# One kernel, four moves: normalization order, an exponential's place, load order, and the split of the last sum

**Profiler page.** How to read it: one execution, slowest core, us unless ns; L and a number is a source line. 1 busy time by engine, 2 the same in 40 slices (tenths; PEclk the granted TensorE clock), 3 DMA queues, 4 the chain that set the end, 5 groups by cost and what they waited for, 6 DMA issues and landing times.

```text
span 1352.7 us, 21523 instructions
## 1 busy us (share of the span) xinstructions
PE 1039.6 (77%) x4513; PEld 704.8 (52%) x4513; DVE 810.5 (60%) x2604; ACT 792.8 (59%) x1934; POOL 758.3 (56%) x811
## 2 busy tenths in 40 slices
PE   1486898658988898677766674899999999996308
PEld 0254565427677676343433342856666566665307
DVE  6999989497877777787787776401020312104455
ACT  4478999925776676699998892333332433323014
POOL 2140000356777777777777772077777777777420
PEclk9897888858777877789899987599999999998559
DMA  4020000224565554333333337012112121113912
GB/s 136 8 93 3 0 0 0 93 78 160 173 195 174 172 191 157 105 104 105 105 105 105 105 102 162 11 25 73 41 41 50 46 57 40 40 41 94 402 43 95
DMA packets 73334, 126.13 MB, mean 93 GB/s; under 512 B 20700, under 2 KB 51234, under 8 KB 73298
## 3 DMA queue, kind: packets, MB, share of 16 engines
q0 software_dynamic: 31728, 64.95, 18.1%
q1 hardware_dynamic: 38428, 57.60, 12.5%
q10 hardware_dynamic: 3142, 3.20, 0.7%
HBM read 102.19 MB, written 23.49 MB: 93 GB/s over the span
## 4 chain that ended last, share of the span: by engine, by line
PE 46%; DVE 18%; DMA 18%; issue 7%; ACT 5%; POOL 4%; DVEq 1%; ACTq 1%; SPq 0%; POOLq 0%
DMA big_m<-h_rows,region 17%; PE bank L1075 13%; PE bank L1084 13%; PE bank L1010 10%; POOL big_m L554 2%; PE bank L1139 2%; PE bank L1039 2%; DVE big_w L1177 2%; POOL big_m L580 2%; PE bank L951 1%; PE bank L973 1%; ACT big_m L696 1%; ACT big_g L723 1%; DVE big_g L1421 1%; PE bank L899 1%
## 5 line engine op out<-in xcount | busy, mean ns | idle before, releaser
L554 POOL DMA_INDIRECT big_m<-h_rows,region x440 | 422.0, 959 | 295.6 <-issue 210.3
L1010 PE MATMUL bank<-big_m 128*128 128x256 f32 x880 | 328.4, 496 | 126.1 <-DMA big_m<-h_rows,region 91.9
L568 POOL DMA_INDIRECT big_g<-gat_rows,src_sorted x281 | 278.7, 992 | 144.3 <-issue 85.3
L1010 PEld LDWEIGHTS bank<-big_m 128*128 128x128 f32 x880 | 185.0, 239 | 243.6 <-issue 102.2
L1372 DVE TENSOR_TENSOR xs<-xs,bank 128x256 f32 x440 | 183.4, 417 | 122.8 <-PE bank L1010 98.0
L1084 PE MATMUL bank<-big_w,big_h 128*128 128x256 f32 x800 | 185.2, 379 | 0.6 <-ACT big_y L795 0.6
L1075 PE MATMUL bank<-big_t,big_w 128*128 (+1 forms) x448 | 177.2, 551 | 0.7 <-DVEq L1528 0.7
L1084 PEld LDWEIGHTS bank<-big_w,big_h 128*128 128x128 f32 x800 | 145.6, 190 | 34.4 <-issue 9.6
L1075 PEld LDWEIGHTS bank<-big_t,big_w 128*128 128x128 f32 x448 | 79.7, 192 | 87.4 <-issue 83.6
L786 ACT ACTIVATE big_h<-bank,b_sb 128x512 f32<-128x512 f32 (+1 forms) x112 | 71.1, 641 | 89.0 <-PE bank L1075 87.8
L795 ACT ACTIVATE big_y<-bank 128x256 f32<-128x256 f32 x100 | 38.3, 383 | 141.5 <-PE bank L1086 141.5
(11 more groups left out here) (374 smaller groups left out, 1529.3 us busy)
## 6 DMA issues: line engine op xcount, KB each, us to landing
big_t<-gat_key_rows SPq DMA_DIRECT2D x24, 768.0 KB, 4.7
expert_rows<-big_y SPq DMA_DIRECT2D x24, 512.0 KB, 2.9
big_m<-h_rows,region POOLq DMA_INDIRECT x440
big_g<-gat_rows,src_sorted POOLq DMA_INDIRECT x281, 2.4
big_w<-in_L_ffn_W SPq DMA_DIRECT2D x8, 512.0 KB, 7.4
big_g<-expert_rows SPq DMA_DIRECT2D x7, 512.0 KB, 15.7
h_rows<-big_y SPq DMA_DIRECT2D x25, 128.0 KB, 1.7
xs<-in_x ACTq DMA_DIRECT2D x1, 3072.0 KB
```

The source lines that it names most:

```text
L554: pool.indirect_dma_start(rows[:, k % slots, :], None, table, bass.IndirectOffsetOnAxis(ap=numbers[:, k:k + 1], axis=0)).then_inc(landed[k ...
L568: pool.indirect_dma_start(GT[:, k, :], None, gat_dram, bass.IndirectOffsetOnAxis(ap=src_sorted[:, k:k + 1], axis=0)).then_inc(gat_in[sum(k ...
L1010: nc.tensor.matmul(agg_bank(u), S1[:, u, :], msgs[:, u, :], start=True, stop=True).then_inc(S["slots_free"], 1)
```

**Old kernel.**

| what | value |
|---|---|
| time, median of 3 runs | 1355.33 us (1353.17 to 1356.04) |
| profiled execution, its own time | 1354.53 us |
| profiled execution, span | 1352.7 us |
| mean granted TensorE clock | 0.853 of full speed |
| busy PE / DVE / ACT / POOL | 1039.6 / 810.5 / 792.8 / 758.3 us |
| second normalization, end of last gathered sum to the last turned tile | 831 to 873 us |
| experts | 880 to 1239 us |
| last sum over experts | 1318 to 1347 us |

**Task.**

```python
x = x + _L0_gnn_ref(_layernorm(x), W, bias, src, dst, edge_weight)      # x: 3125 x 256, 53125 edges
x = x + _L0_ffn_ref(_layernorm(x)[None], W_gat, ..., edge_index)[0]

# inside _L0_ffn_ref
h = (x_flat @ W_gat).reshape(M, HEADS, NUM_EXPERTS)          # 4 heads, 4 experts
e = leaky_relu(a_src[src] + a_dst[dst])                      # 32768 edges and one loop per node
alpha = softmax of e over the edges of one dst
agg = segment_sum(h[src] * alpha) + b_gat
scores = _layernorm(agg, gamma, beta).reshape(M, HEADS, NUM_EXPERTS).mean(1)
g = softmax over the top 2 experts, 0 for the others
out = sum over e of g[e] * (gelu(x @ W1[e] + b1[e]) @ W2[e] + b2[e])    # hidden 512
```

**Change tried.**

- In the second normalization TensorE runs 20 products of 512 columns that nobody reads before the first tile, and 20 more after the eighth. VectorE takes the second part's statistics between the copies of the first part's turned tiles, and copies the projected rows into the table in place of ScalarE, two tiles behind.
- The exponential of the fifth block (75 columns) is issued inside the last 128-node expert block, after the hidden layer of its third expert.
- Of the expert-row loads that had been issued together after the gather's end, 6 stay there and 8 wait until the sums are stored.
- The last sum is split 9 tiles to TensorE and 16 to VectorE (12 and 13 before).

```diff
--- before.py
+++ after.py
@@ -112,7 +112,7 @@
     COLS = 1 + HEADS + CH + HEADS
     FIRST_AT = 40
     Y_EARLY, Y_GT, DIAGS = 1, 7, 4
-    PE_TILES = [t for t in range(1, NT, 2)]
+    PE_TILES = [t for t in range(NT) if t * 9 // NT != (t + 1) * 9 // NT]
     DVE_TILES = [t for t in range(NT) if t not in PE_TILES]
     B2_ROWS = 68
     T5 = 5
@@ -364,7 +364,8 @@
             return bank[(0, 1, 4, 5)[n % 4]][:, 0:D]
 
         LN_PARTS = (range(0, 8), range(8, NT))
-        TAKE_LAG = 6
+        TAKE_LAG = 2
+        WARM = 20
 
         def agg_bank(u):
             return bank[(0, 1, 4, 5)[u % AGG]][:, 0:D]
@@ -373,7 +374,7 @@
         names = """ld_src ld_dst ld_wt ld_x ld_w ld_keys ld_ffw pads_set consts dve_step pool_step
             counts_ready counts_mm ends_ready ends_mm geq_ready geq_mm rank_rows rank_mm
             sums_a squares_a scale_a var_a std_a xn_ready_a xn_T_a xnT_copied_a proj_mm_a proj_taken_a
-            var_b std_b scale_b xn_ready_b xn_T_b proj_mm_b proj_taken_b xT_done
+            var_b std_b scale_b xn_ready_b xn_T_b warm_mm proj_mm_b proj_taken_b xT_done
             hots_ready hots_used group_copied group_T_mm group_T_copied ogc_ready moved_mm
             edges_ready onehot_ready slots_free act_squares act_relu act_onehot_ready agg_free
             bias_added ranks_done keys_ready tile_hots_ready
@@ -471,11 +472,11 @@
                 sp.wait_ge(y_stored[s], 16 * (EX // 2) * (NBLK + 1))
             sp.wait_ge(S["down_mm"], 2 * TB + EX * (NBLK * TB + 1))
             sp.wait_ge(gat_in[len(ENDS) - 1], 16 * (ENDS[-1] - ENDS[-2]))
-            for t in range(Y_EARLY, Y_EARLY + 14):
+            for t in range(Y_EARLY, Y_EARLY + 6):
                 load_y(t)
             sp.wait_ge(S["sums_sent"], 16 * len(ENDS))
             sp.wait_ge(S["cols_T"], 1)
-            for t in range(Y_EARLY + 14, Y_EARLY + 14 + Y_GT):
+            for t in range(Y_EARLY + 6, Y_EARLY + 14 + Y_GT):
                 load_y(t)
             sp.wait_ge(S["carried"], 1)
             for t in range(Y_EARLY + 14 + Y_GT, NT):
@@ -635,22 +636,12 @@
                 nc.scalar.activation(xn[:, t % T5, :], xs[:, t, :], ACT.Identity, scale=rstd[:, 3, t:t + 1],
                                      bias=mv[:, t, 0:1]).then_inc(S["xn_ready_b"], 1)
 
-            def take(t):
-                act.wait_ge(S["proj_mm_b"], t + 1)
-                nc.scalar.activation(GT[:, t, :], projected_b(t), ACT.Copy).then_inc(S["proj_taken_b"], 1)
-
-            taken = 0
             for n, tiles in enumerate(LN_PARTS):
                 act.wait_ge(S["var_b"], n + 1)
                 nc.scalar.activation(rstd[:, 1, tiles[0]:tiles[-1] + 1], rstd[:, 0, tiles[0]:tiles[-1] + 1], ACT.Sqrt).then_inc(S["std_b"], 1)
                 act.wait_ge(S["scale_b"], n + 1)
                 for t in tiles:
                     apply(t)
-                    while n and taken <= t - TAKE_LAG:
-                        take(taken)
-                        taken += 1
-            for t in range(taken, NT):
-                take(t)
 
         @block.scalar
         def _(act):
@@ -820,8 +811,10 @@
                     hidden(P, e, (NBLK * EX + e) * KH, all_before - TB if e == 0 else all_before + e - 1)
                 if e:
                     rows(1, e - 1, all_before + e - 1, (NBLK * (EX // 2) + (e - 1) // 2) * 16)
-
-            for k in range(NBLK - 2, len(ENDS)):
+                if e == 2:
+                    exponentials(NBLK - 1, ex_e[:, :, 0:ENDS[NBLK - 2] - ENDS[NBLK - 3]])
+
+            for k in range(NBLK - 1, len(ENDS)):
                 exponentials(k + 1, ex_e[:, :, 0:ENDS[k] - ENDS[k - 1]])
             exponentials(len(ENDS) + 1, x_exp)
             for n, tiles in enumerate((range(0, 20), range(20, NT))):
@@ -899,7 +892,17 @@
                     last = nc.tensor.matmul(projected_b(t), xT[:, k, t * P:(t + 1) * P], wgat_sb[:, k, :], start=(k == 0), stop=(k == KD - 1))
                 last.then_inc(S["proj_mm_b"], 1)
 
+            def unread_products(nth):
+                for n in range(WARM):
+                    last = nc.tensor.matmul(bank[7][:, 0:512], ident_h[:, :], iota16[:, :], start=True, stop=True)
+                last.then_inc(S["warm_mm"], 1)
+                pe.wait_ge(S["warm_mm"], nth)
+
+            unread_products(1)
             for t in range(NT + 2):
+                if t == len(LN_PARTS[0]):
+                    pe.wait_ge(S["proj_taken_b"], 4)
+                    unread_products(2)
                 if t < NT:
                     transpose(t)
                 if t > 1:
@@ -1495,19 +1498,44 @@
             dve.nop().then_inc(S["perm_taken"], 1)
 
 
-            for n, tiles in enumerate(LN_PARTS):
+            def gather_stats(t):
+                steps.mark(V.bn_stats(stats[:, t, :], xs[:, t, :]))
+
+            def scale_part(n):
+                tiles = LN_PARTS[n]
                 part_of = slice(tiles[0], tiles[-1] + 1)
-                for t in tiles:
-                    steps.mark(V.bn_stats(stats[:, t, :], xs[:, t, :]))
                 steps.wait()
                 for t in tiles:
                     steps.mark(V.bn_aggr(mv[:, t, :], stats[:, t, :]))
                 steps.wait()
                 inverse_deviation(rstd[:, :, part_of], mv[:, part_of, 1], "b", n + 1)
                 V.scalar_tensor_tensor(mv[:, part_of, 0], mv[:, part_of, 0], -1.0, rstd[:, 3, part_of], ALU.mult, ALU.mult).then_inc(S["scale_b"], 1)
-            for t in range(NT):
+
+            def copy_turned(t):
                 dve.wait_ge(S["xn_T_b"], t + 1)
                 V.tensor_copy(xT[:, :, t * P:(t + 1) * P], turned_b(t).rearrange("p (k n) -> p k n", k=KD)).then_inc(S["xT_done"], 1)
+
+            def take(t):
+                dve.wait_ge(S["proj_mm_b"], t + 1)
+                V.tensor_copy(GT[:, t, :], projected_b(t)).then_inc(S["proj_taken_b"], 1)
+
+            early, late = LN_PARTS
+            for t in early:
+                gather_stats(t)
+            scale_part(0)
+            for i, t in enumerate(early):
+                for s in late[i * len(late) // len(early):(i + 1) * len(late) // len(early)]:
+                    gather_stats(s)
+                if t < len(early) - 2:
+                    copy_turned(t)
+                if TAKE_LAG <= t < len(early) - 2:
+                    take(t - TAKE_LAG)
+            scale_part(1)
+            for t in range(len(early) - 2, NT):
+                copy_turned(t)
+                take(t - TAKE_LAG)
+            for t in range(NT - TAKE_LAG, NT):
+                take(t)
 
 
             for t in range(NT):
```

**Predicted.** The prediction took three serial stretches, each bounded by something else, so gains add: 7 (second normalization) + 2.5 + 2.5 (end of the experts, last store) + 5 (last sum) = 17 us, so 1338 us, range 1331 to 1347 us.

**Effect.** Run time went down by 1.1%.

The changed kernel took 1341.51 us, median of 4 runs (1336.72 to 1342.32), against 1355.06 us (1353.17 to 1356.04): ratio 0.9894, 95% interval 0.9872 to 0.9916. The profiled execution took 1340.79 us. First the page of the changed kernel: its span, the busy times, and the chain that ended last by engine.

A forecast was written before the change was run, and what follows sets the result against it.

The forecast's parts named there:

- Second normalization: TensorE sets the pace at 1.17 us a tile, half clock; 17 tiles remain after the second part's statistics; gain counted 7 us.
- a case with the clock held: Second normalization: unread products hold full clock, a tile costs about 0.65 us, bounded by VectorE's two copies; 10 us earlier.
- one with the clock fallen: Second normalization: the clock falls again despite the unread products; 1.5 to 5 us of gain remain.
- The reason given for doubt: Second normalization: the narrow products had kept TensorE busy for 14 us at 0.50 without raising the clock.
- That the experts would move by as much as the table: After the second normalization: the table and the gather following it move by as much as the experts do.
- End of the experts: Fifth exponential moved up frees VectorE about 7 us sooner, only about 2.5 us gained; last store about 2.5 us less.
- The last store: Last store of sums, 6.09 us beside the row loads; with six loads ahead of it, about 2.5 us less.
- Last sum: End of span: TensorE's three tiles less bring it to 1341 us, VectorE with 16 ends at 1342.6; gain 5 us.
- The way to the other side: Half-clock products (some 8.5 us each) delay tiles, clock falls anyway, deferred loads land late: 1359 us; chance of slower 0.03.

**Why the prediction was right in its total, and not in every term.**

The forecast was 1338 us within 1331 to 1347 us, as the sum of 7 us in the second normalization, 5 us at the end of the experts and 5 us in the last sum. Measured were 1341.51 us. That the total came so near is in part luck: one term was 3.9 us too small, another 4.8 us too large. The main cause of the gain is TensorE's clock in the second normalization. The 20 unread products (512 columns each, their result never read) that end where the second part's tiles begin let those run at full clock, 0.62 us a tile instead of 1.17. Without the products the changed kernel took 1351.07 us (ratio to the kernel before 0.9958 instead of 0.9894, so 8.7 us of the gain gone). The kernel before with nothing added but such products, 20 and then 36, took 1345.52 us (0.9929, 9.6 us faster).

- **Second normalization, counted as 7 us: right mechanism, too small.** From the gathered indices to the table's store took 43.6 us before and 32.8 us after, 10.9 us less by the unrounded times. The sum averaged a case with the clock held (10 us) and one with the clock fallen (1.5 to 5 us). The clock was held: 0.62 us a tile, where 0.65 was forecast, and what set it was TensorE, busy without a break, and not VectorE's two copies as forecast (VectorE was busy 5.06 of 6.00 us). The reason given for doubt, that this stream kept TensorE busy at 0.50 without raising the clock, is true at half clock and says nothing about full clock. The stream doesn't raise the clock, but it holds it: 1.00 from 855 to 866 us after the products. In the kernel before with such products, 20 and then 36, the stage took 31.0 us, so no gain of the overlapped statistics and VectorE's copies shows once the clock is held. Without products they save 3.1 us (40.5 instead of 43.6 us).
- **That the experts would move by as much as the table: wrong.** The first gather moved 8.7 us (880.53 to 871.82), TensorE's first expert product only 6.5 us (880.47 to 873.97). The experts wait for 7.4 us of other work of VectorE. Before, that began with VectorE's last turned tile at 873.0 us, 2.2 us before ScalarE completed the table; now VectorE copies the table's rows itself and begins it at 866.6 us, when the table is complete. TensorE's clock was then 0.50 for the first 6.2 us of the experts, against 3.5 us before. So the experts ended late against the gathers. With the fifth exponential put back behind them, the sixth block of gathered rows began 373.0 us after the first gather, against 369.9 us before, and the experts' last product ended 362.2 us after it, against 358.7 us before.
- **End of the experts, counted as 2.5 + 2.5 us: the step that failed.** First gather to gates took 435.9 us before and 435.7 us after. The forecast had the early exponential start the sixth block 2.5 us sooner against the gathers, and saw no price in what VectorE would then run beside them. The sixth block began 369.8 us after the first gather, against 369.9 us before and 373.0 us with the exponential put back: the 3.2 us that the move gave only made up for the late experts. The early exponential put VectorE's 20 scans, 6.36 us, beside the last gather, whose issue took 5.02 instead of about 0.94 us; with the exponential put back it took 0.94 us again. Earlier blocks show the same in the kernel before: with scans from 1056.76 to 1061.74 us, the gather issued at 1058.95 us took 3.60 us. The Trainium skill, "SBUF — State Buffer", section "Who interferes with whom", says that a VectorE instruction with two SBUF inputs contends with a GpSimd instruction that reads SBUF. By that rule the scans, which read two arrays, stall the gather, which reads its indices; the trace agrees in the gather that waits, but the one issued 0.76 us into the 6.36 us of scans took only 1.09 us.
- **The last store, counted as 2.5 us sooner: wrong.** It took 6.09 us both times. Stores of 2.2 MB and 0.9 MB stood ahead of it on its own queue, and six loads (3 MB) are enough to keep all transfers busy until it lands: DMA share 1.0 from 1248 to 1256 us. With no loads ahead it took 2.21 us; then the late loads slowed the last gather of node sums from 2.25 to 5.29 us and the time was 1340.29 us. With the exponential put back it took 2.21 us too (1340.36 us), and with both the exponential and 14 loads as before 5.38 us (1342.93 us). With six loads and the early exponential the store took 6.09, 5.62 (tiles split 12 and 13), 7.56 (second group of products only) and 7.91 us (no products); with 14 loads and the late one 6.09 us before, 5.83 and 5.91 us with products added there, and the 5.38 us. So fewer loads alone didn't speed it up. What the two moves give together stays open: first gather to gates took 437.4 and 438.1 us in the two kernels with the clock held and neither move, and 435.3 to 437.2 us in three with both.
- **Last sum, counted as 5 us: right.** Gates to end went from 36.3 to 31.3 us; with 12 and 13 tiles put back it was 35.3 us, with TensorE last again.
- **The way to the other side** had the products at half clock and the tiles held up behind them. Both happened, and cost little: the second group took 6.83 us and ended 2.5 us after the first scaled tile was ready (852.3 us).

Between the 17 us of the forecast and the 13.9 us by which the spans differ lie the 4.8 us that the experts' end didn't give and the 2.3 us by which this execution reached the stage late, less the 3.9 us that the normalization gave beyond 7. The late start is no work of the change: the other executions profiled, two of them of the kernel before with only products added, reached the stage at 833.5 to 836.9 us, so the kernel before was early there in the one execution that was profiled. Why stays open.

**What to carry to other kernels.**

A clock that a narrow stream can't raise may still be held by it: give TensorE dense unread work that ends exactly where the stream begins, and check that no wait of some microseconds lies between. Before an engine is made to work earlier, look at what shares a port or a queue with it in that stretch. A small store that follows large ones on its queue waits for them, and for loads on another queue that share the transfer rate: 6.09 us here with 3.1 MB of stores ahead and 3 MB of loads beside them, 2.21 us without the loads.

**What the runs showed of the hardware that was not expected.**

- The same stream of small fp32 products (128 and 24 columns) stayed at a granted clock of 0.50 through 26 us of unbroken work (846 to 872 us in the kernel before), and at 1.00 through 14 us of it once it began there (850 to 864 us in the kernel before with 20 and 36 products added). With short pauses in it, as in the changed kernel's first part (TensorE busy 1.80 of 2.00 us from 842 to 844 us), it lost the clock at 846 us. The Trainium skill, "TensorE: Matmul & The Clock Gate", section "What's actually happening", says that the chip sets the clock by how busy TensorE has been recently. Here the busy share was 6.00 of 6.00 us in either state, so the busy share that the profile prints doesn't tell which of the two it will be. What in the stream makes the difference wasn't tried.
- An idle gap of 2.7 us between 20 products and the stream was followed by the loss of the clock: it fell within that gap (1.00 until 848 us, 0.86 from 848 to 849, 0.50 from 849 on; TensorE idle from 846.3 to 849.0 us) and never came back in the stream (the kernel took 1356.56 us, no gain).
- A gather beside scans took 5.02 us to issue instead of 0.94, and 5.03 us in the kernel without products: it lasted until just after VectorE's 20 scans had ended (1238.52 and 1239.34 us in the changed kernel). The first gather issued after the scans began took only 1.05 to 1.10 us.
